# A four-stage layer pipeline on one core: the first tile's scores and softmax move into the round that makes K, mask added by GpSimd

## The chip, the cores and the metric

The kernel runs on one core of one Trainium2 chip. The time is the device time of one execution in microseconds. Engines are named as in the profile: PE (TensorE matmul), PEld (its weight load), DVE (VectorE), ACT (ScalarE), POOL (GpSimd), SP (SyncE, which only issues DMAs here).

## What is computed

128 sequences of 64 tokens of width 256 go through four layers:

- an adapter: `gelu(x @ down)`, one of 16 expert matrices chosen per sequence, `@ up`, residual, layer norm with gamma and beta;
- an attention block: `x = ln(src) * (1 + scale) + shift`; q, k, v with 16 heads of 16; `scores = q k / 4 + attention_bias`, then `where(src_mask, -inf, scores)`, softmax, context, output projection and residual; layer norm, `gelu2(h @ W1 + b1) @ W2 + b2`, residual;
- a rotation of every four features by two angles per sequence;
- a gated low-rank response: `h + strength * (h @ basis ... @ resp_w + biases)`.

All is f32 (the first feed-forward product is made of three float32r products).

## The kernel before, in words

A supertile `s` is 4 tiles of 128 rows (a tile is 2 sequences), 512 rows; there are 16. After a prologue (weights, orthogonal bases, the gelu of the down projection for all rows) every engine runs rounds `j` from -1 to 17. In round `j` four stages work on four supertiles at once: **front** on `f = j + 1` (expert, up, two norms, `modulate`, then Q, V, K), **att** on `j` (scores, softmax, context of tiles 0 to 3), **post** on `p = j - 1` (output projection, norm, W1, W2), **rear** on `r = j - 2` (rotation, basis projection, gate, response). Rounds 2 to 14 have all four; they are one hardware loop.

The order within a round is written out by hand for each engine, in `rnd` of each block; engines run in order and meet at semaphores. `Done` objects name the steps of each engine and stage in their order; `at(step, round)` gives the count to wait for.

**PSUM.** `ps_s` (2 banks) holds one tile's scores at a time; `ps_o` holds the context; the other 4 banks (`ps_l`) are handed out by `bank_of`, in which a use waits until the reader of the bank's previous use is done (`bank`, L762). Before, the uses lie in one ring of 48 (L701) and take banks 0, 1, 2, 3 in turn.

**Softmax of a tile.** PE writes the mask as two bf16 matmuls of `ident16` by `maskneg` (L786) and adds the 16 small q-k products (L791, `scores`, L774). DVE adds the bias tile `fs[i]` that a DMA of 512 KB brought (L1016) and takes row maxima (L1018). POOL subtracts them (`sub`, L1358). ACT takes exp in place (L1212). PE transposes (`probs_t`, L802), ACT copies (`probs`, L1217), PE makes the context (L814). DVE sums the exps (`denominators`, L1022) and inverts them, POOL widens the result (`spread`, L1364), PE transposes it at the round's end (L824) and DVE normalises (L1030). The DMA of the next bias tile waits for the sum (SP, L736).

**Other names that the text uses.** `projected_low` (DVE, L1139) releases the bank of `basis_proj` (L937). `ff` on ACT (L1260, L1261) reads a W1 bank and writes `tz`, a double buffer that DVE's `ff` (L1106) reads. `ff2` (L924) is W2, in half `a` (after W1 parts 0 to 3) and half `b` (4 to 7). DVE's `ff2a` (L1112) releases the banks of half a. `x_by_feature` (L853) feeds DVE's `modulate` (L1085), POOL's `shifts` (L1353), and these let PE begin Q (`project_f`, L862), V (L872) and K. `keys` (ACT, L1233) turns K into `kbd`, which scores need. `gather` (POOL, L1335) fetches expert matrices with 4 indirect DMAs; `up_bias` (L1341) adds a bias to the next input. `expert` on PE begins with a full transpose of `ident` (L833).

In the order of before, scores 0 come after the output projection at the start of round `j`; DVE has all four softmaxes and the first three sums ahead of or beside `modulate`:

```
L1162 if att: softmax(0, j)
L1167 if att: softmax(1, j)
L1174 if att: softmax(2, j)
L1182 if att: denominators(1, j)
L1184 if post: ff2a(p)
L1185 if att: softmax(3, j)
L1186 if post: ff(range(HF, HF + 2), p)
L1187 if front: modulate(f)
```

Of the kernel before, what the change touches and what calls it, by code (L numbers as in the profile page):

```python
# [73 lines left out]
def build(nc, a, out):  # L74
    ctx = ExitStack()
    with ctx:
# [26 lines left out]
        ident16 = sb("ident16", [P, P], BF16)  # L103
# [43 lines left out]
        with scr, nc.Block() as block:  # L147
# [117 lines left out]
            def _(pool):  # L265
# [34 lines left out]
                for i in range(R):  # L300
# [171 lines left out]
            def _(dve):  # L472
# [100 lines left out]
                for i in range(R):  # L573
# [46 lines left out]
                    elif i == 22:  # L620
# [58 lines left out]
        att_pe = Done(sem("att_pe"), ["sc0", "sc1", "ta0", "tb0", "o0", "sc2", "ta1", "tb1", "sc3", "o1",  # L679
                                      "ta2", "tb2", "o2", "ta3", "tb3", "o3", "ct0", "ct1"])  # L680
        att_dve = Done(sem("att_dve"), ["add0", "max0", "add1", "max1", "add2", "max2", "den0", "rc0",
                                        "den1", "rc1", "add3", "max3", "den2", "rc2", "den3", "rc3",
                                        "cn0", "cn1"])
        att_pool = Done(sem("att_pool"), ["sub0", "sub1", "xres", "sub2", "rcx0", "rcx1", "sub3", "rcx2", "rcx3"])
        att_act = Done(sem("att_act"), ["exp0", "ta0", "tb0", "exp1", "ta1", "tb1", "exp2", "ta2", "tb2", "exp3",
                                        "ta3", "tb3", "cu0", "cu1"])
        w1s = [[f"w1_{f}" for f in range(half * HF, (half + 1) * HF)] for half in range(2)]
        post_pe = Done(sem("post_pe"), ["wo0", "wo1", "yr0", "yr1", "hr0", "hr1"] + w1s[0] + ["w2a_0", "w2a_1"]
                       + w1s[1] + ["w2b_0", "w2b_1"])
# [9 lines left out]
        rear_act = Done(sem("rear_act"), ["x2t0", "x2t1", "pj", "h1", "g2"])  # L699

        ring = ["y2r0", "y2r1", "wo0", "wo1", "ex", "yr0", "yr1", "x2r0", "x2r1", "up0", "up1", "ta0", "tb0", "proj",  # L701
# [3 lines left out]
        bank_of = {use: i % 4 for i, use in enumerate(ring)}  # L705
        assert len(ring) % 4 == 0
# [13 lines left out]
        def _(sp):  # L720
# [36 lines left out]
        def _(pe):  # L757
# [16 lines left out]
            def scores(i, s, j):  # L774
                if i == 0:

                    pe.wait_ge(front_act.sem, front_act.at("k1", s))
                    prev = ("add3", s - 1)
                else:
                    prev = (f"add{i - 1}", s)  # L780
                if not (isinstance(s, int) and s == 0 and i == 0):

                    pe.wait_ge(att_dve.sem, att_dve.at(*prev))
                mv = maskneg[:, bass.ds(s * ST + i, 1), :].to_broadcast([P, H // 2, S])
                for b in range(2):
                    mm(ps_s[:, b, :], ident16[:], mv, start=True, stop=False)  # L786
                for c in range(KC):
                    for h, s2 in ((0, 0), (1, 1), (1, 0), (0, 1)):
# [3 lines left out]
                                  qf[rows_s, c, tk], kbd[rows_s, c, :, tk], start=False, stop=(c == KC - 1))  # L792
                last.then_inc(*att_pe.step(f"sc{i}"))

            def probs_t(i, s, j):

                pe.wait_ge(att_act.sem, att_act.at(f"exp{i}", s))
# [29 lines left out]
            def expert(s, j):  # L827
# [5 lines left out]
                tr(ps[:, ST * S:ST * S + P], ident[:], ident[:])  # L833
# [121 lines left out]
            def rnd(j, front, att, post, rear):  # L955
# [17 lines left out]
                if att: context(0, j, j); scores(2, j, j)  # L973
# [3 lines left out]
                if att: probs_t(1, j, j)  # L977
# [15 lines left out]
                if rear: response(r, j)  # L993
# [500 lines left out]
```

## Time and profile before

| | |
|---|---|
| median of 3 runs (range) | 1330.1 us (1329.02 to 1331.19) |
| the profiled execution's own time | 1331.49 us |
| its span in the profile | 1329.7 us |
| busy PE / PEld | 1174.0 us (88%) / 716.9 us (54%) |
| busy DVE / ACT / POOL | 929.5 (70%) / 588.1 (44%) / 468.2 us (35%) |
| mean granted clock of PE | 0.93 of full |
| DMA | 70.67 MB, 53 GB/s over the span |
| bias tiles (`fs` from DRAM) | 64 DMAs of 512 KB, 3.2 us from issue to landing |
| rounds 2 to 14 | 13 rounds of 70.7 us |

The 1.8 us between own time and span lie outside what the engines' records cover. The mean clock is low because of the prologue and the first and last rounds. Durations of matmuls overlap (they are pipelined), so for PE the distance from start to start is what counts. "Idle before" is time in which the engine stood still until the named releaser was done.

### The profile page before, as it was taken

How to read it: one execution, taken by the hardware profiler on the slowest of the kernel's cores; microseconds unless marked ns; L12 is line 12 of the kernel's file. 1: busy time of each engine (PE TensorE's matmuls, PEld its weight loads, DVE VectorE, ACT ScalarE, POOL GpSimd, SP SyncE). 2: the span in 40 equal slices, each digit the busy share in tenths (PEclk: the TensorE clock that was granted, in tenths of full speed). 3: DMA queues.
4: the chain of work that ended last, by engine and by line, in shares of the span. 5: the costliest groups of instructions: out<-in, count | busy, mean ns of one | idle time of the engine just before them, and what ended most of it. 6: DMA issues, size and time to landing. Idle time of an engine off the chain costs nothing.

```text
span 1329.7 us, 21993 instructions
## 1 busy us (share of the span) xinstructions
PE 1174.0 (88%) x7424; PEld 716.9 (54%) x7424; DVE 929.5 (70%) x1802; ACT 588.1 (44%) x1059; POOL 468.2 (35%) x532
## 2 busy tenths in 40 slices
PE   5899568898998999899999898989989898998986
PEld 2465344555555555555555555555555555554553
DVE  6765354949595968777695959595959586786643
ACT  3343044454545453535444544445454535354422
POOL 3223434333334334334334343333343343332210
PEclk9855588999999999999999999999999999999987
DMA  6224102010202020111111020202020201110000
GB/s 227 98 80 148 34 18 71 33 56 33 71 16 87 16 70 17 67 35 65 37 49 54 32 71 32 71 32 71 16 87 16 78 8 67 35 63 17 17 0 32
DMA packets 27607, 70.67 MB, mean 53 GB/s; under 512 B 4725, under 2 KB 11449, under 8 KB 27577
## 3 DMA queue, kind: packets, MB, share of 16 engines
q1 hardware_dynamic: 25528, 68.18, 14.9%
q0 software_dynamic: 2048, 2.10, 0.5%
q8 instruction: 17, 0.28, 0.1%
q14 instruction: 14, 0.11, 0.0%
HBM read 59.78 MB, written 10.49 MB: 53 GB/s over the span
## 4 chain that ended last, share of the span: by engine, by line
issue 43%; POOL 19%; PE 14%; DVE 10%; ACT 3%; POOLq 1%; DVEq 0%; ACTq 0%
POOL fs L1358 4%; PE ps_l L908 4%; POOL wsel L1335 3%; POOL x L1376 2%; PE ps_l L924 2%; POOL frs L1347 2%; PE ps_l L862 2%; POOL rcx L1364 2%; POOL xt L1353 1%; DVE tok L1064 1%; PE ps_l L881 1%; DVE big L1106 1%; PE ps_l L872 1%; POOL prs L1347 1%; DVE fs L1016 1%
## 5 line engine op out<-in xcount | busy, mean ns | idle before, releaser
L924 PE MATMUL ps_l<-big,w 128*128 128x512 f32 x512 | 230.5, 598 | 11.1 <-ACT kbd L1233 11.1
L1358 POOL TENSOR_TENSOR fs<-fs,mx 128x1024 f32<-128x1024 f32 x64 | 127.2, 1987 | 190.9 <-DVE mx L1018 190.9
L1260 ACT ACTIVATE tz<-ps_l,tanh_b 128x512 f32<-128x512 f32 x128 | 88.0, 688 | 181.1 <-PE ps_l L908 156.9
L1106 DVE SCALAR_TENSOR_TENSOR big<-tz 128x512 f32<-128x512 f32 x128 | 141.4, 1135 | 26.2 <-ACT tz L1261 25.9
L924 PEld LDWEIGHTS ps_l<-big,w 128*128 128x128 f32 x512 | 93.5, 190 | 115.9 <-issue 111.8
L908 PE MATMUL ps_l<-hh,w1h 128*128 128x512 f32 x256 | 91.4, 440 | 33.5 <-DVE yt L1112 30.7
L1248 ACT ACTIVATE ctok<-ps_l 128x512 f32<-128x512 f32 x32 | 17.4, 595 | 204.1 <-PE ps_l L891 204.1
L1154 DVE SCALAR_TENSOR_TENSOR xin<-ps_l,stren,x 128x256 f32<-128x256 f32 x64 | 26.5, 477 | 113.2 <-PE ps_l L952 113.0
L1212 ACT ACTIVATE fs<-fs 128x1024 f32<-128x1024 f32 x64 | 67.7, 1058 | 79.1 <-POOL fs L1358 78.8
L1016 DVE TENSOR_TENSOR fs<-ps_s,fs 128x1024 f32<-128x1024 f32 x64 | 77.6, 1212 | 33.4 <-PE ps_s L791 32.9
L1116 DVE SCALAR_TENSOR_TENSOR yt<-ps_l,cols,yt 128x512 f32<-128x512 f32 x32 | 24.0, 750 | 97.8 <-PE ps_l L924 97.8
L1217 ACT ACTIVATE ptr<-ps_l 128x512 f32<-128x512 f32 x128 | 70.0, 601 | 50.4 <-PE ps_l L802 50.4
L1233 ACT ACTIVATE kbd<-ps_l,kbias,par 128x512 f32<-128x512 f32 x128 | 87.4, 789 | 2.7 <-PE ps_l L862 2.7
L1261 ACT ACTIVATE tz<-ps_l,half_b 128x512 f32<-128x512 f32 x128 | 87.3, 682 | 0.0
L908 PE MATMUL ps_l<-hl,w1h 128*128 128x512 f32 x256 | 86.6, 422 | 0.0
L908 PE MATMUL ps_l<-hh,w1l 128*128 128x512 f32 x256 | 85.8, 418 | 0.0
L1376 POOL TENSOR_TENSOR x<-x,tz 128x1024 f32<-128x1024 f32 x16 | 37.7, 2353 | 126.5 <-DVE tz L1126 126.5
L802 PE MATMUL ps_l<-ident,fs 128*128 128x128 f32 x512 | 70.6, 281 | 10.4 <-ACT fs L1212 6.2
L1018 DVE TENSOR_REDUCE mx<-fs 128x16 f32<-128x1024 f32 x64 | 78.1, 1220 | 2.2
L1022 DVE TENSOR_REDUCE den<-fs 128x16 f32<-128x1024 f32 x64 | 76.9, 1202 | 2.5 <-PE ps_l L802 2.5
L1364 POOL TENSOR_TENSOR rcx<-rc,ones 128x256 f32<-128x256 f32 x64 | 50.7, 793 | 70.4 <-DVE rc L1024 68.8
L802 PEld LDWEIGHTS ps_l<-ident,fs 128*128 128x128 f32 x512 | 58.3, 142 | 30.8 <-ACT fs L1212 10.0
(223 smaller groups left out, 2290.6 us busy)
## 6 DMA issues: line engine op xcount, KB each, us to landing
fs<-in_fside SPq DMA_DIRECT2D x64, 512.0 KB, 3.2
xin<-in_x SPq DMA_DIRECT2D x32, 512.0 KB, 3.4
out<-xin SPq DMA_DIRECT2D x16, 512.0 KB, 2.9
w<-in_w SPq DMA_DIRECT2D x2, 1024.0 KB, 7.4
gel<-gout SPq DMA_DIRECT2D x16, 128.0 KB, 1.7
gcur<-gel SPq DMA_DIRECT2D x16, 128.0 KB, 2.3
wsel<-in_expert_w,gnow POOLq DMA_INDIRECT x64, 2.4
mask<-in_mask SPq DMA_DIRECT2D x1, 512.0 KB
```

Of the source, the lines that this page charges most:

```text
L802: last = tr(ps[:, m * P:(m + 1) * P], p2[:, b * 4 + m, :], ident[:])
L908: last = mm(ps[:], w[:, k, m * P:(m + 1) * P], x[:, i, :], start=(p == 0 and i == 0), stop=(p == 2 and i == len(w_k) - 1))
L924: last = mm(ps[:], w2[:, f, m * P:(m + 1) * P], big[:, f, :], start=(f == first), stop=(f == end - 1))
L1016: v.tensor_tensor(heads, ps_s[:].rearrange("p s (u k) -> p u s k", k=S), heads, ALU.add).then_inc(*att_dve.step(f"add{i}"))
L1018: v.reduce_max(mx[:, i, :], fs[i][:], axis=AX).then_inc(*att_dve.step(f"max{i}"))
L1022: v.reduce_sum(den[:, i, :], fs[i][:], axis=AX).then_inc(*att_dve.step(f"den{i}"))
L1106: v.scalar_tensor_tensor(big[:, f, :], tz[:, f % 2, 0, :], 1.0, tz[:, f % 2, 1, :], ALU.add, ALU.mult).then_inc(*post_dve.step(f"ff{f}"))
L1233: last = fn(kbd[:, m, g, :], rb(f"k{m}"), ACT.Identity, bias=kbias[:, m, g:g + 1], scale=par[:, g:g + 1])
L1260: fn(tz[:, f % 2, 0, :], rb(f"w1_{f}"), ACT.Tanh, bias=tanh_b1[:, f:f + 1], scale=0.851)
L1261: fn(tz[:, f % 2, 1, :], rb(f"w1_{f}"), ACT.Identity, bias=half_b1[:, f:f + 1], scale=0.5).then_inc(*post_act.step(f"w1_{f}"))
L1358: gp.tensor_tensor(fs[i][:], fs[i][:], mx[:, i, :].unsqueeze(2).to_broadcast([P, H, S]), ALU.subtract).then_inc(*att_pool.step(f"sub{i}"))
L1364: gp.tensor_tensor(rcx[:, i, :].rearrange("p (n w) -> p n w", w=DH), wide, ones[:].unsqueeze(2).to_broadcast([P, H, DH]), ALU.mult).then_i ...
```

## The change

- The mask matmuls of L786 and `ident16` go. `scores` begins with one matmul of `ident` by the 4 columns of `eps`, overwritten by the products; `expert` gets the same instead of its full transpose. POOL adds the mask into the bias tile before DVE adds the scores: `masked`, 4 instructions of 128x1024 a round.
- Tile 0's scores, add, maxima, subtraction and exp are made at the end of the round that makes K (stage front), one round earlier. Its steps have semaphores of their own.
- DVE makes the sums of tiles 1 to 3 after `modulate` and the W1 parts (before: 0 and 1 ahead of it, 2 and 3 after it), W1 parts 4 and 5 after `modulate`, and softmax 3 early in the round.
- PE makes W1 parts 4 and 5 before W2's half a; other steps change places. Banks are given by hand, not by a ring.
- SP loads `x` and the expert input a half round earlier. POOL gathers before the last three `spread`.

```diff
-                mv = maskneg[:, bass.ds(s * ST + i, 1), :].to_broadcast([P, H // 2, S])
-                for b in range(2):
-                    mm(ps_s[:, b, :], ident16[:], mv, start=True, stop=False)
+                mm(ps_s[:, 0, 0:ST], ident[:], eps[:], start=True, stop=True)
...
-                                  qf[rows_s, c, tk], kbd[rows_s, c, :, tk], start=False, stop=(c == KC - 1))
+                                  qf[rows_s, c, tk], kbd[rows_s, c, :, tk], start=(c == 0), stop=(c == KC - 1))
...
+        bank_of = dict(
+            y2r0=0, y2r1=2, wo0=1, wo1=0, ex=2, yr0=1, yr1=2, x2r0=3, x2r1=2, ta0=3, tb0=0, up0=1, up1=0, proj=2,
+            ta1=3, tb1=0, hr0=1, hr1=3, g1=0, g2=1, w1_0=3, w1_1=1, w1_2=0, w1_3=1, ta2=3, tb2=2, w1_4=0, w1_5=3,
+            w2a_0=2, w2a_1=0, xr0=3, xr1=2, w1_6=0, w1_7=1, ta3=2, tb3=3, q0=0, q1=1, v0=2, v1=0, k0=3, k1=1,
+            w2b_0=2, resp0=1, resp1=3, w2b_1=0, ct0=3, ct1=1)
```

The rounds after the change. PE:

```diff
                 if rear: to_tokens("y2r", rear_pe, rear_dve, "rot", "w2b_1", r, j)
                 if post: out_proj(p, j)
-                if att: scores(0, j, j)
                 if front: expert(f, j)
+                if att: scores(1, j, j)
                 if post: to_tokens("yr", post_pe, post_act, "y", "wo1", p, j)
-                if att: scores(1, j, j)
                 if rear:
                     pe.wait_ge(rear_pool.sem, rear_pool.at("x2", r))
                     to_features("x2r", x2, rear_pe, rear_act, "x2t", r, j)
+                if att: probs_t(0, j, j)
                 if front: up(f, j)
-                if att: probs_t(0, j, j)
+                if att: context(0, j, j); scores(2, j, j)
                 if rear:
                     pe.wait_ge(rear_act.sem, rear_act.at("x2t1", r))
                     basis_proj(r, j)
-                if att: context(0, j, j); scores(2, j, j)
+                if att: probs_t(1, j, j)
...
+                if att: context(1, j, j); scores(3, j, j)
+                if rear: gate2(r, j)
                 if post: ff1(range(HF), p, j)
-                if rear: gate2(r, j)
-                if att: scores(3, j, j); context(1, j, j)
-                if post: ff2(0, 0, p, j)
                 if att: probs_t(2, j, j)
+                if post: ff1(range(HF, HF + 2), p, j); ff2(0, 0, p, j)
+                if att: context(2, j, j)
                 if post: ff2(0, 1, p, j)
-                if att: context(2, j, j)
-                if post: ff1(range(HF, HF + 2), p, j)
                 if front: x_by_feature(f, j)
                 if post: ff1(range(HF + 2, FC), p, j)
                 if att: probs_t(3, j, j)
                 if front: project_f("q", wq, front_act, f, j)
                 if att: context(3, j, j)
                 if front: project("v", wv, front_act, f, j); project_f("k", wk, front_act, f, j)
+                if post: ff2(1, 0, p, j)
+                if front: scores(0, f, j)
                 if rear: response(r, j)
-                if post: ff2(1, 0, p, j); ff2(1, 1, p, j)
+                if post: ff2(1, 1, p, j)
                 if att: denominators(j, j)
```

DVE (new order only, one line per step): rotate, out_proj, expert, softmax 1, stats (post), pool, up, norm (post), softmax 2, h_low, stats 0, softmax 3, ff 0 and 1, projected_low, ff 2 and 3, gamma, beta, stats 1, denominators 0, norm 1, strength, ff2a, modulate, ff 4 to 7, denominators 1 to 3, ff2b 0, **softmax 0 of f**, response, ff2b 1, normalise.

POOL:

```diff
                 if rear: x2_sum(r)
-                if att: sub(0, j)
+                if att: sub(1, j); residual(j)
                 if post: rstd(pmv, prs, post_dve, post_pool, "", p)
-                if att: sub(1, j); residual(j)
+                if att: sub(2, j)
                 if front: rstd(fmv[:, 0], frs[:, 0], front_dve, front_pool, 0, f)
-                if att: sub(2, j)
+                if att: sub(3, j)
+                if front: rstd(fmv[:, 1], frs[:, 1], front_dve, front_pool, 1, f)
                 if att: spread(0, j)
-                if front: rstd(fmv[:, 1], frs[:, 1], front_dve, front_pool, 1, f)
-                if att: spread(1, j); sub(3, j)
                 if front: shifts(f)
-                if att: spread(2, j)
-                if att: spread(3, j)
                 if fetch: gather(f + 1); up_bias(f + 1)
+                if att: spread(1, j); spread(2, j); spread(3, j)
+                if front:
+                    for i in T:
+                        masked(i, f)
+                    sub(0, f)
```

ACT: y, x2_t, probs 0, exp 1, probs 1, h_high, gate1, projected, gate2, exp 2, ff 0 to 3, probs 2, ff 4 and 5, exp 3, ff 6 and 7, probs 3, queries, context, values, keys, exp 0 of `f`.

## Rows read from the trace of the kernel before

**Rows 1.** The page's first part: busy time, share of the span, instructions.

```profile
PE 1174.0 (88%) x7424; PEld 716.9 (54%) x7424; DVE 929.5 (70%) x1802; ACT 588.1 (44%) x1059; POOL 468.2 (35%) x532
```

**Rows 2.** Busy time in stretches: two whole rounds, then one round in two parts.

```profile
core 0: us, PE busy (x) PEld busy (x) DVE busy (x) ACT busy (x) POOL busy (x), PEclk, DMA share, GB/s
643.00:713.70 70.70, 65.73 (x440) 40.38 (x439) 53.00 (x96) 33.48 (x58) 27.11 (x28) 0.98 0.14 48
713.70:784.40 70.70, 65.08 (x445) 39.72 (x444) 53.52 (x97) 33.37 (x58) 27.70 (x28) 1.00 0.14 48
650.36:694.14 43.78, 39.73 (x318) 26.46 (x314) 41.80 (x76) 21.44 (x36) 16.54 (x17) 0.96 0.07 24
694.14:721.06 26.92, 26.00 (x126) 13.91 (x126) 11.20 (x21) 12.04 (x23) 10.59 (x11) 1.00 0.25 88
```

**Rows 3.** The same view: PE's longest gap of a round and what follows.

```profile
682.40:684.50 2.10, 0.00 (x1) 0.00 (x0) 2.10 (x6) 0.00 (x0) 0.40 (x1) 1.00 0.71 244
684.50:690.00 5.50, 5.43 (x21) 4.38 (x22) 5.04 (x5) 2.08 (x4) 1.90 (x1) 0.69 0.01 2
```

**Rows 4.** PE's waits over the span: total us, times, longest.

```profile
PE ps_l L908 <- DVE yt L1112: 30.7, 14, 2.4
...
PE ps_l L937 <- DVE tok L1045: 13.3, 13, 1.0
PE ps_l L924 <- ACT kbd L1233: 11.1, 14, 1.2
PE ps_l L862 <- POOL xt L1353: 8.6, 10, 2.0
```

**Rows 5.** PE in order of time (start, us): mask, scores, a matmul of 8 columns.

```profile
648.81 0.59 PE L786 MATMUL ps_s<-maskneg,ident 128*128 x2
649.33 1.09 PE L791 MATMUL ps_s<-kbd,qf 64*64 64x256 f32 x16
...
671.35 0.39 PE L943 MATMUL ps_l<-h,gate_w 64*128 64x8 f32 x2
671.66 0.60 PE L786 MATMUL ps_s<-maskneg,ident 128*128 x2
```

**Rows 6.** The instructions on the bias tiles: ns min/median/max, first and last start.

```profile
L1016 DVE TENSOR_TENSOR fs<-ps_s,fs x64: 1189/1220/1225, 178.4 to 1247.1; 128x1024 f32<-128x1024 f32 x64
L1018 DVE TENSOR_REDUCE mx<-fs x64: 1219/1220/1221, 179.7 to 1248.3; 128x16 f32<-128x1024 f32 x64
L1358 POOL TENSOR_TENSOR fs<-fs,mx x64: 1901/1902/2283, 181.0 to 1249.6; 128x1024 f32<-128x1024 f32 x64
...
L1022 DVE TENSOR_REDUCE den<-fs x64: 1184/1205/1220, 190.7 to 1255.6; 128x16 f32<-128x1024 f32 x64
```

**Rows 7.** DVE in order of time: its product of W1 parts, beside POOL and alone.

```profile
669.51 2.99 DVE L1106 SCALAR_TENSOR_TENSOR big<-tz 128x512 f32<-128x512 f32 x2
...
687.92 2.11 DVE L1106 SCALAR_TENSOR_TENSOR big<-tz 128x512 f32<-128x512 f32 x1 [0.42 <-ACT tz L1261]
690.49 0.69 DVE L1106 SCALAR_TENSOR_TENSOR big<-tz 128x512 f32<-128x512 f32 x1 [0.46 <-ACT tz L1261]
```

**Rows 8.** ACT in order of time: the eight instructions of keys.

```profile
703.82 5.46 ACT L1233 ACTIVATE kbd<-ps_l,kbias,par 128x512 f32<-128x512 f32 x8 [0.17 <-PE ps_l L862]
```

**Rows 9.** POOL in order of time: the rotation's sum, the two shifts.

```profile
647.74 2.35 POOL L1376 TENSOR_TENSOR x<-x,tz 128x1024 f32<-128x1024 f32 x1 [3.66 <-DVE tz L1126]
...
691.96 2.04 POOL L1353 TENSOR_TENSOR xt<-xt,shift 128x512 f32<-128x512 f32 x2 [2.48 <-DVE xt L1085]
```

**Rows 10.** PE in order of time: K of round 0, the mask of round 1.

```profile
217.62 3.60 PE L862 MATMUL ps_l<-xt,wk 128*128 128x512 f32 x8
...
226.57 0.59 PE L786 MATMUL ps_s<-maskneg,ident 128*128 128x512 bf16 x2
```

**Rows 11.** Busy time in stretches: round 15, and round 1 from its expert step.

```profile
1208.27:1264.98 56.71, 51.59 (x375) 30.52 (x374) 41.14 (x61) 23.56 (x40) 15.50 (x13) 0.97 0.03 10
228.12:291.46 63.34, 55.63 (x388) 34.80 (x384) 44.30 (x80) 31.39 (x52) 24.79 (x26) 0.97 0.14 47
```

More of the change, by code:

```diff
@@ L102, in build @@
         ident = sb("ident", [P, P])
-        ident16 = sb("ident16", [P, P], BF16)
         bqk = sb("bqk", [P, 2, KC])
@@ L684, in build @@
[L684 to L685 removed]
+        bias_pool = Done(sem("bias_pool"), ["mk0", "mk1", "mk2", "mk3"])
+        first_pe = Done(sem("first_pe"), ["sc0"])
+        first_dve = Done(sem("first_dve"), ["add0", "max0"])
+        first_pool = Done(sem("first_pool"), ["sub0"])
+        first_act = Done(sem("first_act"), ["exp0"])
@@ L686, in build @@
+        att_act = Done(sem("att_act"), ["ta0", "tb0", "exp1", "ta1", "tb1", "exp2", "ta2", "tb2", "exp3",
                                         "ta3", "tb3", "cu0", "cu1"])
+        by_pe, by_dve, by_pool, by_act = ([first] + [rest] * (ST - 1) for first, rest in (
+            (first_pe, att_pe), (first_dve, att_dve), (first_pool, att_pool), (first_act, att_act)))
         w1s = [[f"w1_{f}" for f in range(half * HF, (half + 1) * HF)] for half in range(2)]
-        post_pe = Done(sem("post_pe"), ["wo0", "wo1", "yr0", "yr1", "hr0", "hr1"] + w1s[0] + ["w2a_0", "w2a_1"]
-                       + w1s[1] + ["w2b_0", "w2b_1"])
+        post_pe = Done(sem("post_pe"), ["wo0", "wo1", "yr0", "yr1", "hr0", "hr1"] + w1s[0] + w1s[1][:2] + ["w2a_0", "w2a_1"]
+                       + w1s[1][2:] + ["w2b_0", "w2b_1"])
@@ L698, in build @@
         rear_pool = Done(sem("rear_pool"), ["x2"])
-        rear_act = Done(sem("rear_act"), ["x2t0", "x2t1", "pj", "h1", "g2"])
-        ring = ["y2r0", "y2r1", "wo0", "wo1", "ex", "yr0", "yr1", "x2r0", "x2r1", "up0", "up1", "ta0", "tb0", "proj",
[3 rows of a table removed]
-        bank_of = {use: i % 4 for i, use in enumerate(ring)}
-        assert len(ring) % 4 == 0
+        rear_act = Done(sem("rear_act"), ["x2t0", "x2t1", "h1", "pj", "g2"])
+        bank_of = dict(
[3 more added lines that the diff above has]
+            w2b_0=2, resp0=1, resp1=3, w2b_1=0, ct0=3, ct1=1)
         def rb(use):
@@ L831, in expert @@
                 pe.wait_ge(gel_in, (s + 1) * 16)
-                tr(ps[:, ST * S:ST * S + P], ident[:], ident[:])
+                mm(ps[:, ST * S:ST * S + ST], ident[:], eps[:], start=True, stop=True)
                 for i in T:
@@ L1181, in rnd @@
                     stats(tok, fst[:, 1], fmv[:, 1], front_dve, 1, f, (front_dve.sem, front_dve.at("beta", f)))
-                if att: denominators(1, j)
+                if att: denominators(0, j)
                 if front: norm(tok, fmv[:, 1], frs[:, 1, 1], front_dve, 1, front_pool, f)
+                if rear: strength(r)
                 if post: ff2a(p)
-                if att: softmax(3, j)
-                if post: ff(range(HF, HF + 2), p)
                 if front: modulate(f)
-                if att: denominators(2, j)
-                if post: ff(range(HF + 2, FC), p)
-                if att: denominators(3, j)
-                if rear: strength(r); response(r)
-                if post: ff2b(0, p); ff2b(1, p)
+                if post: ff(range(HF, FC), p)
+                if att: denominators(1, j); denominators(2, j); denominators(3, j)
+                if post: ff2b(0, p)
+                if front: softmax(0, f)
+                if rear: response(r)
+                if post: ff2b(1, p)
                 if att: normalise(j)
@@ L1210, in exp @@
             def exp(i, s):
-                act.wait_ge(att_pool.sem, att_pool.at(f"sub{i}", s))
-                fn(fs[i][:], fs[i][:], ACT.Exp).then_inc(*att_act.step(f"exp{i}"))
+                act.wait_ge(by_pool[i].sem, by_pool[i].at(f"sub{i}", s))
+                fn(fs[i][:], fs[i][:], ACT.Exp).then_inc(*by_act[i].step(f"exp{i}"))
             def probs(i, s):
@@ L1261, in ff @@
                 fn(tz[:, f % 2, 1, :], rb(f"w1_{f}"), ACT.Identity, bias=half_b1[:, f:f + 1], scale=0.5).then_inc(*post_act.step(f"w1_{f}"))
-            def ff_half(half, s, between=lambda: None):
-                a = half * HF
-                ff(a, s); ff(a + 1, s); between(); ff(a + 2, s); ff(a + 3, s)
             def x2_t(s):
@@ L1289, in rnd @@
                 if post: y(p)
-                if att: exp(0, j)
                 if rear: x2_t(r)
-                if att: probs(0, j); exp(1, j)
-                if rear: projected(r)
+                if att: probs(0, j); exp(1, j); probs(1, j)
                 if post: h_high(p)
-                if att: probs(1, j)
-                if rear: gate1(r)
-                if post: ff_half(0, p)
-                if rear: gate2(r)
+                if rear: gate1(r); projected(r); gate2(r)
                 if att: exp(2, j)
+                if post:
+                    for q in range(HF):
+                        ff(q, p)
                 if att: probs(2, j)
-                if post: ff_half(1, p, lambda: att and exp(3, j))
-                elif att: exp(3, j)
+                if post: ff(HF, p); ff(HF + 1, p)
+                if att: exp(3, j)
+                if post: ff(HF + 2, p); ff(HF + 3, p)
                 if att: probs(3, j)
@@ L1305, in rnd @@
                 if att: context(j)
-                if front: values(f); keys(f)
+                if front: values(f); keys(f); exp(0, f)
             rnd(-1, True, False, False, False)
```

65 lines of the change are left out of this document (34 added, 31 removed), and 3 rows, old and new, of the table ring.

## The prediction

> **What bounds the kernel now.** I read the busy shares first: PE 88%, DVE 70% [rows 1]. That makes PE look like the bound, but a share is a mean over stages, so I read rounds next. The two rounds shown last the same 70.70 us, though PE has 65.08 us of busy time at full clock in one and 65.73 us at 0.98 in the other [rows 2]: PE loses time in one and not in the other, and the round does not care. So something else closes part of it. Cut at the start of Q, the round shows what: in the first 43.78 us DVE is busy 41.80 us and PE 39.73; in the other 26.92 us PE is busy 26.00 us and DVE 11.20 [rows 2]. The first part is DVE's, the second PE's. 13 rounds of 70.7 us are 919 us of the 1329.7.
>
> The waits say the same. PE waits longest for DVE's sum of W2's first half (30.7 us in 14 times, 2.2 a round), then before the basis projection for DVE (1.0), for W2's second half behind ACT's keys (0.8), and for Q behind POOL's shifts, which follow DVE (8.6 us in 10 times) [rows 4]. In the first of these PE has 0.00 of 2.10 us busy, and in the 5.50 us behind it the granted clock is 0.69 [rows 3]: part of the stretch at 1.2 GHz, part at 2.4.
>
> **The change, part by part.** For the steady round I take PE's 65.08 us [rows 2] as its work, change that, and add the waits that the new order leaves.
>
> *Mask off PE.* The two mask matmuls take 649.33 - 648.81 = 0.52 us to the scores [rows 5]. The one of 4 columns that takes their place is not in the trace. An f32 matmul of 8 columns leaves two records and takes 671.66 - 671.35 = 0.31 us [rows 5]; one record of it would be 0.155. I take 0.26, near the upper end since other f32 matmuls leave two records as well. Gain 0.26 a tile, 1.04 a round, between 0.84 and 1.46. The expert's full transpose against such a matmul: nothing, within 0.1 a round.
>
> *Mask onto POOL.* Four more instructions of 128x1024 a round. Nearest are POOL's subtraction, 1.90 to 2.28 us [rows 6], and a sum of two full tiles, 2.35 [rows 9]; the bf16 operand is not in the trace, so it can be dearer. I take 2.35: 9.4 us a round on an engine busy 27.1 of 70.7 [rows 2]. It is hidden if it fits between the last `spread` and what PE needs (below, rival C).
>
> *Softmax 0 and sum 1 out of DVE's part.* Add 1.22 and maxima 1.22 [rows 6] leave it: 2.44. Sum 1 leaves it: 1.21 and its inverse, 1.4 together. W1 parts 4 and 5 on DVE go behind `modulate`: 2.11 + 0.69 = 2.8 [rows 7]. DVE's 41.80 becomes some 35.2 before Q, in PE's part it rises from 11.20 to some 18 of 27. So DVE stops being the bound, and the waits of [rows 4] for L1112 and L1045 lose their cause; in the new order W1 parts 4 and 5 stand between W1's first four and W2, and cover DVE's products.
>
> *What waits instead.* I walked the new order of the round with start-to-start distances, T = 0 at its first transposes. (a) `x2r1` takes the bank of `yr1`, which ACT frees: 0.3. (b) `tb2` takes the bank of `basis_proj`, which DVE frees in `projected_low`, now behind stats 0, softmax 3 and W1 parts 0 and 1 (2.99 beside POOL's subtraction [rows 7]): DVE gets there at T 27.5, PE at 26.8, 0.7. (c) Q's first bank is that of W1 part 6, which ACT frees after DVE's part 4, and that now starts behind `modulate`, beside POOL's shifts of 2.04 us [rows 9]. Beside POOL this product took 2.11 us, alone 0.69 [rows 7]. With 2.1 ACT is done at T 44.3 and PE waits from 43.4, 0.9; with 0.69 nothing waits. I take 0.7. (d) Scores 0 of the next supertile need all of `keys`, 5.46 us on ACT [rows 8], covered by K's second half and the 3.5 us of W2's half b: 0.5 is left. Together 2.2 us.
>
> On (c) a rule of the Trainium skill stands against the change: "GPSIMD Engine Reference", section "Key points", says POOL shares its SBUF interfaces with DVE and contends with DVE instructions that have two SBUF inputs. The pair 2.11 against 0.69 bears it out. By the rule at its fullest (c) would be 0.9 in each round, by no contention 0: 12 us apart over 13 rounds.
>
> New round: 65.1 - 1.0 + 2.2 = 66.2 (rounded), so 4.5 us less, 13 times: **58.5 us**.
>
> *Moved steps that cost nothing, and their cover.* `exp 0` ends ACT's round; PE asks for it some 9 us into the next. POOL runs gather and `up_bias` before three `spread`; these are wanted only at PE's last transposes. SP loads x a half round earlier, and no longer behind the output's DMA. SP's bias loads 1 to 3 now start after `modulate`, one after another, and the masks wait for them; without cover each would cost its 3.2 us of landing. The mask of tile 1 is wanted 20 us after sum 1. DVE's response, now behind softmax 0, must free both banks before the last transposes: it ends with W2's last matmul, within 0.3 us.
>
> *Ends of the pipeline.* Round 0 has no W2 to cover `keys`. K starts at 217.62 and the next mask at 226.57, behind the output projection [rows 10]; with scores 0 directly behind K, PE stands about 3.9 us. PE's `probs_t 0` before `up` also costs DVE some 2 us there. Against that sum 1 is gone. I put it at +4.5. Round 1 has the steady gain, 4.5, of 63.34 [rows 11]: the two cancel. Round 15 takes 56.71 us with 51.59 busy [rows 11]; it loses its scores 0 (1.55 with the mask) and some 4 us of gaps: my walk gives 51.4, **5.3 less**. Rounds 16 and 17 have no softmax: 0.
>
> **Sum.** 1331.5 - 58.5 - 5.3 = 1267.7 for an execution like the profiled one (span 1329.7 and 1.8 around it). The median of the runs is 1.4 lower, so 1266.
>
> **The rivals.** About 0.2% (2.6 us) is what a measurement of this kernel can tell from no change.
>
> A, forecast: PE is the bound in both parts, with the four small waits. 1266. Chance 0.58.
>
> B: DVE's product slips in between the two shifts and the small matmul is one record. Waits and work fall by 0.7 + 0.4 a round: 1266 - 13 x 1.1 = 1252; with (a) and (b) gone as well 1239. For it: in [rows 7] the first of the pair beside POOL started before POOL took hold. Chance 0.15.
>
> C, slower than before: the POOL mask. POOL is free for it from T 52; it must then do four masks, `sub 0` (1.90), and the next round's rotation sum (2.35) before PE wants that at T 74. That leaves 17.5 us, 4.4 us a mask. From there each further us costs four a round, and at 5.5 us a mask the steady gain is gone. At 6 us a mask: 4 x 1.6 = 6.4 a round, 13 x 6.4 = 83 us more than 1266: 1349. Against it: no POOL instruction of this size is above 2.35 us [rows 6, 9]; for it only that none has a bf16 operand. Chance 0.05.
>
> D: the new order leaves 2 to 3 us a round more than I see, since it has some forty bank hand-overs and DVE is still busy 35 of 40 us before Q. One place: if POOL holds DVE in the norms as it does in [rows 7], `norm1` comes at T 39 and not 37.4, PE's transposes before `modulate` wait, and the whole tail follows. 13 x 2.5 = 32 us: 1298. Chance 0.17.
>
> E: the gain on DVE is there but another wait of the old size (2.2) returns in each round, such as Q behind the shifts, so only mask and ends count: 1330.1 - 13.5 - 5.3 = 1311, and round 0's loss may take that to no change. Chance 0.05.
>
> **How the numbers follow.** The forecast is A's. A's own range, from the bounds above (work 0.84 to 1.46, waits 1.5 to 3.0, round 0 between 0 and 8), is 1251 to 1279. The range takes in most of B and D: 1245 to 1295. Faster by over 0.2%: A, B, D and most of E, 0.94. Within 0.2%: 0.01. Slower: C, 0.05.
>
> **What would show it.** Right: rounds of some 66.2 us with PE busy about 64; no wait of L908 for L1112 beyond 0.3 us a round and no gap of 2 us; waits of PE on ACT's keys before the scores of about 0.5 a round; mask instructions of 2 to 2.4 us on POOL, done before DVE's first add; a gap of nearly 4 us behind K in round 0; DVE busy below 90% before Q. Step (c) is wrong if Q never waits for L1260. The forecast fails if the mask takes over 4.4 us, if rounds stay above 68 us, or if PE's busy time a round is not about 1 us below 65.08.

## The result, and the profile of the changed kernel

1254.97 us (median of 4 runs, 1254.15 to 1255.72) against 1329.78 for the kernel before beside it: ratio 0.944, 95% interval 0.942 to 0.945. The forecast was 1266, the range 1245 to 1295. The profiled execution took 1255.49 us, span 1253.7, so the two profiled executions differ by 76.0 us. Where the executions of one kernel fall into a shorter and a longer group (e3 alone), the shorter is compared.

Engines of the changed kernel, to be read beside [rows 1]:

```profile
PE 1143.6 (91%) x7440; PEld 719.8 (57%) x7440; DVE 888.5 (71%) x1802; ACT 586.7 (47%) x1059; POOL 605.7 (48%) x595
```

PE's share rose by three points only. The rounds say more. Busy time in stretches (columns as in [rows 2]): a steady round, its part up to Q, its part from Q, then round 1 and round 15:

```profile
621.43:686.07 64.64, 63.10 (x443) 39.91 (x442) 50.13 (x97) 33.36 (x59) 35.89 (x31) 1.00 0.15 53
621.43:664.30 42.87, 41.95 (x332) 28.42 (x331) 39.20 (x81) 19.75 (x34) 16.85 (x17) 1.00 0.11 40
664.30:686.07 21.77, 21.15 (x113) 11.49 (x112) 10.93 (x17) 13.60 (x25) 19.04 (x16) 1.00 0.24 78
240.25:298.29 58.04, 54.91 (x403) 34.93 (x402) 42.72 (x81) 30.03 (x52) 33.58 (x30) 1.00 0.15 51
1138.61:1189.84 51.23, 47.54 (x358) 30.18 (x357) 34.78 (x59) 23.08 (x40) 12.83 (x12) 1.00 0.05 21
```

A round lasts 64.64 us and PE works 63.10 of them. The first part starts here at the first transposes; in [rows 2] it starts at the expert step, some 7 us later. Cut as there, before and after compare directly:

```profile
626.24:664.30 38.06, 37.41 (x315) 26.00 (x314) 34.86 (x72) 19.23 (x33) 15.80 (x17) 1.00 0.09 31
```

Ahead of Q, PE (41.95 of 42.87, by the other cut 37.41 of 38.06) has overtaken DVE (39.20, by the other cut 34.86, where it was 41.80 of 43.78). The granted clock is full throughout, where before 5.50 us of one round had 0.69 [rows 3].

**How long a round of before is.** The stretches of 70.70 us in [rows 2] are not exact rounds. From Q to Q the kernel before has rounds of two lengths, five of 70.06 to 70.16 us and eight of 70.68 to 70.83, 70.5 on average. One of each:

```profile
694.14:764.29 70.15, 64.53 (x440) 39.18 (x440) 53.17 (x97) 34.19 (x61) 27.12 (x28) 1.00 0.14 49
764.29:835.11 70.82, 65.71 (x439) 40.40 (x440) 52.24 (x97) 32.80 (x58) 27.11 (x28) 0.98 0.14 48
```

The longer is the one in which the granted clock falls behind the wait of 2.17 us for DVE's sum, as in [rows 3]; in the shorter the same wait is followed by a full clock:

```profile
755.27:760.80 5.53, 5.53 (x28) 4.63 (x29) 5.34 (x5) 3.12 (x5) 1.90 (x1) 1.00 0.01 4
```

With the starts of rounds 2, 15 and 16 as marks, the 76 us split so:

| stretch | before | after | difference | predicted |
|---|---|---|---|---|
| up to round 2 | 291.46 | 298.29 | +6.8 | 0 |
| rounds 2 to 14 | 916.8 | 840.3 | -76.5 | -58.5 |
| round 15 | 56.71 | 51.23 | -5.5 | -5.3 |
| rounds 16, 17 | 64.7 | 63.9 | -0.9 | 0 |

PE's waits over the span (total us, times, longest), beside [rows 4]:

```profile
PE ps_l L855 <- DVE tok L1067: 18.9, 2, 10.7
PE ps_s L788 <- ACT kbd L1235: 14.2, 16, 3.8
PE ps_l L883 <- DVE ctok L1033: 5.6, 14, 2.2
...
PE ps_l L804 <- DVE pj L1142: 4.6, 13, 0.4
PE ps_l L900 <- ACT ctok L1250: 4.5, 15, 0.3
```

The first is in rounds -1 and 0. The others come once a round: (d) 0.47 for the keys, (b) 0.35, (a) 0.30, and 0.27 before the output projection, 1.4 in all of the 1.54 us that PE stands idle in a round. The wait of W1 for DVE's sum (2.2 a round before) is gone, and Q waits for nothing in a steady round: (c) did not come.

DVE beside POOL's shifts, which is place (c); the three views are DVE, POOL and ACT in order of time:

```profile
661.58 1.26 DVE L1109 SCALAR_TENSOR_TENSOR big<-tz 128x512 f32<-128x512 f32 x1
```

```profile
661.25 1.04 POOL L1350 TENSOR_TENSOR xt<-xt,shift 128x512 f32<-128x512 f32 x1 [3.96 <-DVE xt L1088]
...
662.25 1.49 POOL L1350 TENSOR_TENSOR xt<-xt,shift 128x512 f32<-128x512 f32 x1
```

```profile
662.88 0.69 ACT L1262 ACTIVATE tz<-ps_l,tanh_b 128x512 f32<-128x512 f32 x1 [8.46 <-DVE big L1109]
663.47 0.68 ACT L1263 ACTIVATE tz<-ps_l,half_b 128x512 f32<-128x512 f32 x1
```

DVE's product of part 4 started 0.33 us into the first shift and ended at 662.84, 0.55 us after it: it took 1.26 us, alone 0.69 [rows 7]. So it slipped in between the two shifts, and the second shift took 1.49 us, the first 1.04. ACT, which had stood for the product, starts at 662.88. The bank is free at 664.15, Q starts at 664.30.

The mask on POOL, ns min/median/max, beside POOL's subtraction in [rows 6]:

```profile
L1355 POOL TENSOR_TENSOR fs<-fs,maskneg x64: 2109/2118/2128, 168.4 to 1129.8; 128x1024 f32<-128x1024 f32 x64
```

PE around scores 1 of a steady round: the 4-column matmul takes 562.73 - 562.41 = 0.32 us, in two records:

```profile
562.41 0.39 PE L788 MATMUL ps_s<-eps,ident 128*128 128x4 f32 x2
562.73 1.09 PE L793 MATMUL ps_s<-kbd,qf 64*64 64x256 f32 x16
```

Round 0, PE in order of time:

```profile
207.47 1.97 PE L855 MATMUL ps_l<-ident,tok 128*128 128x128 f32 x8 [8.16 <-DVE tok L1067]
...
221.43 3.60 PE L864 MATMUL ps_l<-xt,wk 128*128 128x512 f32 x8
...
228.86 0.39 PE L788 MATMUL ps_s<-eps,ident 128*128 128x4 f32 x2 [3.83 <-ACT kbd L1235]
229.17 1.99 PE L793 MATMUL ps_s<-kbd,qf 64*64 64x256 f32 x16
231.09 1.78 PE L826 MATMUL ps_l<-ident,rcx 128*128 128x128 f32 x8
235.04 5.37 PE L883 MATMUL ps_l<-ctok,wo 128*128 128x512 f32 x8 [2.17 <-DVE ctok L1033]
```

and the last of them in the kernel before:

```profile
223.03 3.70 PE L881 MATMUL ps_l<-ctok,wo 128*128 128x512 f32 x8 [0.94 <-DVE ctok L1030]
```

K starts 3.8 us later than in [rows 10], and from K to the start of round 1 (240.25, before 228.12) it is 18.8 us instead of 10.5. Round 0 lost 12.1 us, not 4.5. The same kernel's stretches there:

```profile
225.00:235.00 10.00, 4.04 (x27) 2.63 (x26) 3.64 (x4) 3.80 (x6) 5.59 (x4) 0.83 0.00 0
235.00:240.00 5.00, 4.96 (x8) 2.21 (x9) 0.75 (x1) 1.06 (x1) 0.68 (x1) 0.66 0.00 0
```

Behind K, PE is busy 4.04 of 10 us, and then the output projection runs at a granted clock of 0.66 (5.37 us, before 3.70).

### The profile page after: what moved, and what is told of

It reads as the page before. It is cut to its first block, busy times and chain, and to the rows that moved or that the text cites. A ratio compares the mean times of both kernels' runs of the same rounds, so it can differ in the third digit from the quotient of the medians.

```text
span 1253.7 us, 22098 instructions
## 1 busy us (share of the span) xinstructions
PE 1143.6 (91%) x7440; PEld 719.8 (57%) x7440; DVE 888.5 (71%) x1802; ACT 586.7 (47%) x1059; POOL 605.7 (48%) x595
## 4 chain that ended last, share of the span: by engine, by line
PE 61%; DVE 9%; issue 9%; ACT 8%; POOL 1%; DVEq 0%; POOLq 0%; ACTq 0%
PE ps_l L910 10%; PE ps_l L926 9%; PE ps_l L864 7%; ACT kbd L1235 6%; PE ps_s L793 5%; PE ps_l L883 5%; PE ps_l L874 5%; PE ps_l L804 4%; PE ps_o L816 3%; PE ps_l L847 2%; PE ps_l L939 2%; DVE fs L1019 2%; PE ps_l L900 2%; DVE xin L1157 2%; PE ps_s L788 2%
## 5 line engine op out<-in xcount | busy, mean ns | idle before, releaser
L1109 DVE SCALAR_TENSOR_TENSOR big<-tz 128x512 f32<-128x512 f32 x128 | 120.4, 965 | 32.1 <-ACT tz L1263 31.6
L1355 POOL TENSOR_TENSOR fs<-fs,maskneg 128x1024 f32<-128x1024 f32 x64 | 134.0, 2118 | 0.0
L910 PE MATMUL ps_l<-hh,w1h 128*128 128x512 f32 x256 | 87.1, 421 | 3.0 <-DVE yt L1115 1.6
L910 PE MATMUL ps_l<-hh,w1l 128*128 128x512 f32 x256 | 81.3, 399 | 0.0
L910 PE MATMUL ps_l<-hl,w1h 128*128 128x512 f32 x256 | 80.9, 397 | 0.0
L1342 POOL TENSOR_TENSOR frs<-fmv,eps 128x4 f32<-128x4 f32 x32 | 6.4, 201 | 148.8 <-DVE fmv L1060 148.8
```

The source lines that it names most:

```text
L910: last = mm(ps[:], w[:, k, m * P:(m + 1) * P], x[:, i, :], start=(p == 0 and i == 0), stop=(p == 2 and i == len(w_k) - 1))
L1109: v.scalar_tensor_tensor(big[:, f, :], tz[:, f % 2, 0, :], 1.0, tz[:, f % 2, 1, :], ALU.add, ALU.mult).then_inc(*post_dve.step(f"ff{f}"))
L1355: gp.tensor_tensor(fs[i][:], fs[i][:], maskneg[:, bass.ds(s * ST + i, 1), :].to_broadcast([P, H, S]), ALU.add).then_inc(*bias_pool.step(f" ...
```

## The experiments

"Period" is the time from Q to Q in a steady round: 70.5 on average before (70.15 or 70.8), 64.64 after. The kernel before took 1331.1 us beside the first four, 1330.6 beside the next four, 1330.8 beside the last four.

**e1, the mask back on PE.** In the changed kernel the two bf16 mask matmuls and their identity take the place of the 4-column one, and POOL's mask goes:

```diff
-                mm(ps_s[:, 0, 0:ST], ident[:], eps[:], start=True, stop=True)
+                mv = maskneg[:, bass.ds(s * ST + i, 1), :].to_broadcast([P, H // 2, S])
+                for b in range(2):
+                    mm(ps_s[:, b, :], ident16[:], mv, start=True, stop=False)
...
-                    for i in T:
-                        masked(i, f)
```

> The changed kernel with the mask back on PE (two bf16 matmuls a tile) and no mask instruction on POOL. Theory 1 (PE bounds the changed round, the POOL mask is hidden): in the changed kernel the small matmul takes 0.31 us to the scores, the mask pair took 0.52, so 0.21 a tile, 0.84 a round, 64 tiles: 13 us slower than 1255, 1268. Rival (the mask is the main part of the gain): 1285 or more. Rival (POOL's four masks cost something in each round): below 1262.

1271.27 us, period 65.66: +1.02 a round, nearer the 1.04 predicted than the 0.84 of the distances. The mask term was right.

**e2, the mask alone moved in the kernel before.** Order and banks untouched, POOL adds the mask behind its `spread`:

```diff
-                mv = maskneg[:, bass.ds(s * ST + i, 1), :].to_broadcast([P, H // 2, S])
-                for b in range(2):
-                    mm(ps_s[:, b, :], ident16[:], mv, start=True, stop=False)
+                mm(ps_s[:, 0, 0:ST], ident[:], eps[:], start=True, stop=True)
...
+                if front:
+                    for i in T:
+                        masked(i, f)
```

> The kernel before, with only the mask moved from PE to POOL (in front of the gather). Theory 1 (DVE bounds the round of before up to Q): only tile 0's 0.21 us lies on a path that counts, the rest turns into longer waits for DVE: 3 to 6 us faster than 1330, some 1325, rounds of 70.4. Rival (mask off PE is worth its full PE time wherever it stands): 13 us faster, 1316. Rival (mask is the main part): 1300 or less.

1322.13 us, ratio 0.994 (0.992 to 0.996), periods of 69.65 to 70.24, 69.97 on average: -0.56. PE reaches DVE's sum earlier and waits longer for it (PE's waits in that kernel):

```profile
PE ps_l L904 <- DVE yt L1108: 33.9, 14, 2.7
```

That was 30.7 [rows 4]. Where DVE closes the part, freeing PE is repaid in part only; 0.23 us a round of what the mask freed went into that wait.

**e3, softmax 0 back in round j.** Scores, softmax, subtraction and exponential of tile 0 return to where they were; with it I put `up` ahead of `probs_t 0` on PE:

```diff
+                if att: scores(0, j, j)
                 if front: expert(f, j)
...
-                if att: probs_t(0, j, j)
                 if front: up(f, j)
+                if att: probs_t(0, j, j)
...
-                if front: softmax(0, f)
```

> The changed kernel with scores, softmax and exp of tile 0 back at the start of the round that uses them. Theory 1: DVE has 2.44 us more before Q against some 1.2 us of room (norm 1 ends 1.2 us before PE wants it), so 1.2 a round more, less the 0.5 wait for keys that goes: rounds of 65.3 to 65.6, less 5 us back in round 0: 1258 to 1265. Rival 2 (what counts is only PE's order of the W1 parts): rounds of 64.2, 1245 to 1250. Rival (moving softmax 0 is nearly the whole gain): rounds of 68 or more.

One execution took 1303.2 us, three took 1334 to 1340. The shorter is 48.2 us above the changed kernel, 3.7 a round if all of it is put on 13 rounds, and far above the 1258 to 1265 that I expected. The trace is of a longer execution (1338.73 us, periods of 69.76 to 71.49), so it is read for its waits and not for its length. PE in order of time shows a wait that neither kernel has:

```profile
664.52 0.66 PE L804 MATMUL ps_l<-ident,fs 128*128 128x128 f32 x4 [2.18 <-DVE tok L1048]
```

The second half of the transposes takes a bank that DVE's `up` frees, and DVE now does `up` behind softmax 0. My second edit made that wait, so the run mixes two things. e12 parts them.

**e12, the same with `probs_t 0` kept ahead of `up`.** As e3, without its middle hunk.

> The changed kernel with the first tile's scores, softmax, subtraction and exponential back in round j as before, TensorE still having that tile's transposes ahead of the first matmuls of up (the run e3_softmax0_back had them the other way round, and there TensorE stood 2.2 us a round for VectorE's up). My theory: the move itself is worth the wait of the transposes for the exponential of tile 0, 1 to 2 us a round, so the period is 66 to 67 us against 64.64 and the time about 1280 (1270 to 1290). Rival: the whole 5.1 us a round that e3_softmax0_back lost belong to the move, whatever the order: period near 69.8, about 1320 or more. Rival 2: only the order of e3 cost; without it the period stays below 65.2, under 1263.

1298.18 us, ratio 0.976 (0.974 to 0.977). The move is worth 2.3 us a round, and 1.5 more in some rounds. Two rounds of this one execution, and the 5 us behind a wait in a round of each kind:

```profile
409.72:478.22 68.50, 65.06 (x442) 41.41 (x441) 50.26 (x97) 33.49 (x58) 35.93 (x33) 0.98 0.14 50
...
613.65:680.63 66.98, 63.54 (x442) 39.93 (x441) 50.29 (x98) 33.38 (x58) 35.93 (x32) 1.00 0.15 51
...
443.11:448.00 4.89, 4.89 (x48) 4.13 (x48) 2.59 (x9) 2.14 (x3) 3.07 (x5) 0.65 0.00 0
...
714.04:719.00 4.96, 4.96 (x67) 3.63 (x68) 4.20 (x13) 2.03 (x3) 3.07 (x5) 1.00 0.01 4
```

PE in order of time, in a round of the first kind (443.11) and in one of the other (714.04):

```profile
443.11 1.83 PE L804 MATMUL ps_l<-ident,fs 128*128 128x128 f32 x8 [1.71 <-ACT fs L1214]
...
714.04 1.09 PE L804 MATMUL ps_l<-ident,fs 128*128 128x128 f32 x8 [1.71 <-ACT fs L1214]
```

Same kernel, same work, same wait of 1.71 us for the exponential: behind one the clock fell, behind the other not, and the rounds differ by 1.52 us. So the move's worth is one wait of 1.71 (and 0.5 for DVE's add) plus, in some rounds, what the clock adds to it. The mean over rounds 2 to 14 is about 3 us, which is most of why 1280 was too low. The rival that put the loss on e3's order (under 1263) falls. The other one took its 5.1 a round from e3's longer execution, and its 1320 falls too; but of the 48.2 us of e3's shorter execution 43.2 are here without e3's order. So nearly all of e3's loss is the move's, and its order on PE cost some 5 us, by one execution.

**e4, W1's parts 4 and 5 behind W2's first half again,** on PE alone:

```diff
-                if post: ff1(range(HF, HF + 2), p, j); ff2(0, 0, p, j)
+                if post: ff2(0, 0, p, j)
                 if att: context(2, j, j)
                 if post: ff2(0, 1, p, j)
+                if post: ff1(range(HF, HF + 2), p, j)
```

> The changed kernel with W1 parts 4 and 5 behind W2's first half on PE, as before. Theory 1 and rival 2 both: the wait for DVE's sum of W2 returns, since DVE finishes it at T 38.3 and PE would be there at 35.5: 2.9 a round, rounds of 67.5, 1293; the clock may fall behind the gap again. Rival (with DVE unloaded the order of PE no longer matters): under 0.5 a round, below 1262.

1324.61 us, ratio 0.996 (0.995 to 0.997), period 69.41: +4.8, not +2.9. PE's waits:

```profile
PE ps_l L910 <- DVE yt L1116: 23.8, 16, 1.6
...
PE ps_l L855 <- ACT tz L1264: 20.1, 14, 1.4
...
PE ps_l L926 <- ACT ptr L1220: 17.2, 15, 2.3
```

Three waits, where I had reckoned with the first and part of the second: the matmuls of parts 4 and 5 wait for DVE's sum, the transposes behind them for ACT to free a bank of theirs, and W2 itself for the copy that these parts used to cover. In the round of 628.69 they are 1.60, 1.43 and 1.04 us, 4.07 of the 4.8. Undoing one reorder on PE takes four fifths of the steady gain away.

**e5, sum 1 ahead of `norm 1` on DVE; e6, DVE's parts 4 and 5 ahead of `modulate`:**

```diff
-                if att: denominators(0, j)
+                if att: denominators(0, j); denominators(1, j)
```

> The changed kernel with DVE's sum of tile 1 back ahead of norm 1 (1.43 us). Theory 1: norm 1 has 1.2 us of room before PE wants it, so 0.2 to 0.3 a round: 1258. Rival (every us on DVE before Q counts in full): 1.4 a round, 1274. Rival (DVE has room enough): 1255.

```diff
+                if post: ff(range(HF, HF + 2), p)
                 if front: modulate(f)
-                if post: ff(range(HF, FC), p)
+                if post: ff(range(HF + 2, FC), p)
```

> The changed kernel with DVE's W1 products 4 and 5 ahead of modulate. Step (c) of the prediction feared the place behind modulate, beside POOL's shifts. Theory 1: modulate starts 1.3 us later, the shifts end at T 43.6 and Q, which now starts 0.5 us behind them, waits 0.8: 1265. Rival (the place beside the shifts costs a wait for W1 part 6's bank): same or faster, 1250 to 1255.

1257.2 and 1260.0 us, periods 64.76 (+0.12) and 65.08 (+0.44). The changed kernel has a little room on DVE ahead of Q: DVE's `norm 1` ends at 658.41 and the transposes that want it start at 659.58, 1.17 us later. 1.4 us more there cost 0.12. In e6 the two products take 1.28 us ahead of `modulate`, POOL's shifts behind it 2.05 us instead of 2.49, and only 0.44 reached PE. What e5 and e6 delay is no bound by itself.

**e7 and e8, the price of the POOL mask.** One and two more sums of 128x1024, of constants that nobody reads, ahead of each mask. In e7:

```diff
             def masked(i, s):
+                for e in range(1):
+                    gp.tensor_tensor(idle[:, e * ST + i], w2[:, 0:4, :], w2[:, 4:8, :], ALU.add)
```

> The changed kernel with one more POOL instruction of 128x1024 (a sum of constants that nobody reads, some 2.3 us) ahead of each mask: POOL's masks cost twice as much. Rival C's reckoning with the measured start of the masks (T 52.8): 17.8 us for the four pairs, subtraction 1.9, rotation sum 2.35 end at T 74.9 where PE wants the sum at 72.5: 2.3 a round, 1287. If POOL's place at the round's end has more room than reckoned: 1255. If POOL work there already costs DVE or PE something: above 1295.

> As the run before, with two such instructions ahead of each mask, some 6.8 us a mask. Rival C's reckoning: 27.2 us, ends at T 84.3, 11.7 us a round beyond what PE wants: 1255 + 13 x 11.7 + some 5 in the rounds around = 1412, slower than the kernel before. If the threshold is wrong the step from the run before to this one is not 9.4 a round.

1307.2 us (ratio 0.982) and 1464.93 us (1.101); periods 68.29 and 78.49. The added sum took 2.3 us. PE's waits, e7 and then e8:

```profile
PE ps_l L901 <- POOL x L1381: 32.1, 14, 4.7
```

```profile
PE ps_l L901 <- POOL x L1381: 160.8, 15, 12.0
```

Both queue up where rival C put it: behind the rotation's sum on POOL, which stands behind the masks. In e7, at some 4.45 us a mask (2.12 + 2.34), the wait is 2.03 to 2.09 in a steady round, about as its expectation reckoned (2.3) from room left on POOL; the period grew by 3.65. The rest is the clock, in e7 straight behind that wait:

```profile
656.70:659.00 2.30, 2.05 (x14) 1.81 (x13) 1.93 (x9) 1.15 (x3) 2.30 (x3) 0.72 0.00 0
659.00:664.00 5.00, 5.00 (x62) 3.77 (x60) 2.90 (x7) 2.07 (x3) 1.53 (x3) 0.79 0.00 0
```

The second sum cost 10.2 us a round, four times 2.3 and a little: POOL is then the bound.

**e9, `projected_low` one place earlier on DVE,** to take away wait (b):

```diff
+                if rear: projected_low(r)
                 if att: softmax(3, j)
                 if post: ff(range(0, 2), p)
-                if rear: projected_low(r)
```

> VectorE makes projected_low one place earlier, ahead of the softmax of tile 3. That takes away the wait of the transposes of tile 2 for their bank (0.35 us a round in 13 rounds), if nothing else is late: theory, 1255.0 - 4.5 = about 1250.5. Rival: the basis product is not there that early, VectorE stands, the softmax of tile 3 comes later and the time stays within 2 us of 1255 or goes above it.

1257.3 us (1257.06 to 1257.63), ratio 0.945, period 64.80: 0.16 longer. Wait (b) is gone, and PE's waits have a new one:

```profile
PE ps_l L910 <- ACT ptr L1219: 6.1, 14, 0.4
```

0.43 a round: the next matmuls of W1 take the bank of those very transposes and now stand for ACT's copy of them, which (b) had covered. Removing one small wait of this ring made the next.

**e10, round 0 in an order of its own.** PE has `up` ahead of scores 1, DVE `up` and the front stage's work ahead of the softmaxes, POOL the second rstd and the shifts earlier (the same kind of hunk on POOL left out here):

```diff
+                if att and not post:
+                    expert(f); up(f); softmax(1, j)
+                    stats(tok, fst[:, 0], fmv[:, 0], front_dve, 0, f, (front_dve.sem, front_dve.at("up1", f)))
+                    softmax(2, j)
+                    times_gamma(f)
...
```

> Round 0 alone is put in another order: TensorE has up ahead of the scores of tile 1 and the transposes of tile 0, VectorE has the front stage's work ahead of its softmaxes, GpSimd the second rstd and the shifts earlier. Theory (round 0 lost 12 us because the front stage of round 1's tokens stood behind an attention stage that has no other work to cover it): x_by_feature starts some 8 us earlier, time about 1247 (1244 to 1250). Rival: round 0 is bound by the chain of softmaxes and by the keys of GpSimd and ScalarE; what is won at x_by_feature is given back at the scores of tile 0 and at out_proj, time 1253 or more.

**e11, both.**

> Both edits together: e9_pjl_earlier and e10_round0. They lie in different rounds (2 to 14 against 0), so my theory is that they add: 1255.0 - 4.5 - 8 = about 1242.5. Rival: one or both give nothing, and then this run is that of the other one alone.

e10: 1252.84 us (1252.52 to 1254.05), ratio 0.942 (0.940 to 0.943). e11: 1254.79 (1254.41 to 1255.56). The changed kernel's ratio is 0.944 (0.942 to 0.945): the intervals overlap, while each execution of e10 is a little faster than each of the changed kernel, which did not run beside it, so its gain of 2 us is likely and not shown. PE of e10 in order of time:

```profile
205.24 1.97 PE L855 MATMUL ps_l<-ident,tok 128*128 128x128 f32 x8 [6.30 <-DVE tok L1068]
...
218.72 3.60 PE L864 MATMUL ps_l<-xt,wk 128*128 128x512 f32 x8
...
226.15 0.59 PE L788 MATMUL ps_s<-eps,ident 128*128 128x4 f32 x2 [3.83 <-ACT kbd L1250]
...
232.55 5.48 PE L883 MATMUL ps_l<-ctok,wo 128*128 128x512 f32 x8 [1.99 <-DVE ctok L1034]
```

Against the changed kernel's trace the transposes come 2.2 us earlier, not 8, and all behind them keeps that: K 2.7, output projection 2.5 earlier. My theory had the right place and a wrong size; its rival's claim that the gain is given back is wrong too. The four us behind K stand untouched (3.83, then 1.99, then 5.48 long). e11 is e10 and e9 added within the noise: -2.1 + 2.3 give +0.2, measured -0.2.

## Why the prediction came out as it did

Faster, by a mechanism that was mostly right, and 11 us too little: 18.0 us too few in rounds 2 to 14, against 6.8 too few lost in rounds 0 and 1.

**The bound moves from DVE to PE: shown.** PE busy 41.95 of 42.87 us ahead of Q, no gap of 2 us, no wait of W1 for the sum. DVE has 34.86 us there by the cut of [rows 2], where I reckoned 35.2. It is still busy 91 to 92% of that part, just above the "below 90%" that I had named as a sign, and e5 and e6 show about 1 us of room. e2 shows that without the new order the mask brings 0.56 of its 1.02.

**The mask: right in size.** 0.84 a round by the distances (four times 0.52 - 0.31) and 1.02 by e1; predicted 1.04 with 0.26 for the small matmul, which is 0.31 to 0.32. On POOL 2.12 us, predicted 2.35.

**A reading that was wrong: the round of before.** I wrote that PE loses time in one of the two rounds and "the round does not care". It does: from Q to Q the round with the fallen clock lasts 70.8 us and the other 70.15. I had laid a stretch of 70.70 on both. That DVE closed the first part stands all the same, for of the 1.18 us more that PE is busy only 0.67 reached the round.

**PE's work in a steady round: mis-sized.** I took 65.08 - 1.04 = 64.0; measured 63.10. The stretch of the 65.08 runs from the last transposes at 713.70 to 784.40, but the next round's begin at 783.86: 0.54 us of the next round are counted in. The exact round at full clock has 64.53 us busy. The mask takes 0.84 to 1.02 of that, and 0.4 to 0.6 remain in which nothing was edited. Part of it stands at stops. The run e4 shows it, with the matmuls of the changed kernel and three more stops in a round at a full clock: busy 63.79, not 63.10.

```profile
628.69:698.10 69.41, 63.79 (x442) 39.77 (x440) 50.10 (x97) 33.37 (x58) 35.87 (x32) 1.00 0.15 49
```

And so do the response's four matmuls, which before stood ahead of a wait for the keys; by line, before (713.70 to 784.40) and after (621.43 to 686.07):

```profile
L952 PE MATMUL ps_l<-resp,pj 100*128 100x256 f32 x4 | 1.0, 381 | 0.0
```

```profile
L954 PE MATMUL ps_l<-resp,pj 100*128 100x256 f32 x4 | 0.7, 308 | 0.0
```

So some 0.2 us of busy time at each stop is no work; of what in the records it comes is not settled.

**The waits: 2.2 predicted, 1.4 measured.** (a) 0.3 was 0.30, (b) 0.7 was 0.35, (d) 0.5 was 0.47. (c) 0.7 was 0: the product slipped in between the shifts. This is half of rival B's condition (the small matmul left two records, not one), and B's 1252 was nearer than A's 1266. The 0.27 before the output projection I had not seen. The period shows 66.2 - 64.64 = 1.56 less than forecast, 20.3 us over 13 rounds: 0.54 of the next round counted in, some 0.7 of waits, the rest work. The error is 18.0 and not 20.3 because a round before took 916.8 / 13 = 70.5 on average, not 70.7. A's own range of 1251 to 1279 left out the bounds of round 0 that stand beside it; with them it is some 1247 to 1283.

On (c), the rule of "GPSIMD Engine Reference", section "Key points", in the Trainium skill (contention with DVE's instructions of two SBUF inputs) predicted 0.9 at its fullest. The trace agrees that there is contention, for DVE's first product took 1.26 us there and 0.69 alone, and POOL's two shifts 2.49 for 2.04; the wait it would have made did not come, since that product ended between the shifts.

**Where the gain of a steady round came from,** 70.5 to 64.6: idle time of PE fell from 5.62 us (a round of before at full clock) to 1.54, which is 4.1; the mask is 0.8 to 1.0 and busy time that went with the stops some 0.5. A clock that no longer falls behind the gap in eight of 13 rounds is 0.4, so it is no rival to the rest.

**The W1 order carries more than I said, and the parts do not add.** Undone alone, the W1 order costs 4.8 us a round, the move of softmax 0 2.3 to 3.9 (some 3.0 on average), the mask 1.0, sum 1 0.1, DVE's parts 4 and 5 0.4: at least 8.6 for a gain of 5.9. That two of them keep PE from the same waits is the likely reading; no run undid both.

**Round 0: the term that failed.** I put +4.5; it was +12.1. Named were the 3.9 us behind K (3.83) and 2 us for `probs_t 0` ahead of `up`. K came 3.8 us late. Missing was what queues behind the wait for the keys. The change puts scores 0 ahead of the last transposes, so these and the output projection stand behind it too, and the clock has fallen by then: K's end, scores and transposes take 1.6 us more, PE waits 2.17 for DVE where it waited 0.94, and the projection takes 1.67 more. 3.8 + 3.83 + 1.6 + 1.23 + 1.67 = 12.1. Of the first 3.8 us, 0.4 stood already at Q of round -1 (160.57 for 160.13), and e10's order takes 2.7 back; a version with the last transposes ahead of scores 0 in this round was not tried. Round 1 gained 5.3 (58.04 for 63.34), predicted 4.5.

**Round 15: right.** 51.23; the walk gave 51.4. Rounds 16 and 17 gained 0.9 that I had at 0; the granted clock there is 0.89 for 0.82, and which wait brought that was not followed.

**Rivals.** C's place is confirmed by e7 and e8, its condition not met (2.12 us, not 4.4). D and E did not come.

## What to carry to other kernels

Cutting a round where one engine hands the bound to another, and comparing busy time with length on each side, found the gain. But cut a round at the same instruction at both ends: here a stretch half a microsecond too long hid that rounds came in two lengths, and made a third of the error of a steady round. Busy time taken from a stretch with stops also overstates the work a little. Of a reorder, walk also the rounds at the ends, where the cover is missing: everything queued behind a new wait counts, not the wait alone. And undo one piece at a time: the pieces need not add up, and a small wait removed can uncover the next (e9).

## What the runs showed of the hardware

The granted clock can answer to short stops. Behind the same wait of 2.17 us in the kernel before it was 0.69 for 5.5 us in one round and full in another, which makes rounds of 70.8 and 70.15 us. Behind one of 1.71 us it was 0.65 for 4.9 us in some rounds and full in others (e12: 68.50 and 66.98 us in one execution). Behind one of 2.05 us it was 0.72 and 0.79 (e7). Behind e4's waits of 1.0 to 1.6 us, three in a round, it stayed full in rounds 2 to 14. So a wait of about 2 us can cost nearly twice its length (e7: 2.05 us of wait, 3.65 of period), and which rounds pay is not told by the wait alone.

DVE's product of two SBUF operands and POOL's instructions delayed each other: a product that started 0.33 us into a shift took 1.26 us, alone 0.69, and ended 0.55 us behind that shift, and the next shift took 1.49 us for 1.04.

POOL's sum with a bf16 mask broadcast along the keys took 2.12 us, between its subtraction (1.90) and the sum of two full f32 tiles (2.35) [rows 6, 9]. A sum of f32 weights written as bf16 took 2.34 (e7), no less than one written as f32.
